# Two adapter layers on one core: the second column group of layer 1 as split fp32r products

**Profile.** How to read it: one execution, slowest core, us unless ns; L and a number is a source line. 1 busy time by engine, 2 the same in 40 slices (tenths; PEclk the granted TensorE clock), 3 DMA queues, 4 the chain that set the end, 5 groups by cost and what they waited for, 6 DMA issues and landing times.

```text
span 151.0 us, 2884 instructions
## 1 busy us (share of the span) xinstructions
PE 145.0 (96%) x938; PEld 131.7 (87%) x938; DVE 78.2 (52%) x175; ACT 44.8 (30%) x106; POOL 59.1 (39%) x102
## 2 busy tenths in 40 slices
PE   6999799999999999999999999999999999999990
PEld 5689689999898999989898999999899989898860
DVE  2655604649185356433851673457355525555841
ACT  3077802741055115130523153013201320224300
POOL 3000105302861393048603890488239125950500
PEclk9999999999999999999999999999999999999999
DMA  4999999968994758183928383748016001500322
GB/s 88 395 392 381 412 399 412 415 198 352 419 411 120 289 174 310 20 322 114 346 55 312 117 342 79 319 126 365 0 77 196 4 10 64 201 12 0 140 66 77
DMA packets 9055, 32.21 MB, mean 213 GB/s; under 512 B 1296, under 2 KB 1616, under 8 KB 6992
## 3 DMA queue, kind: packets, MB, share of 16 engines
q1 hardware_dynamic: 6160, 23.82, 42.6%
q0 software_dynamic: 2400, 7.87, 14.2%
q10 hardware_dynamic: 480, 0.33, 0.7%
HBM read 27.82 MB, written 4.19 MB: 212 GB/s over the span
## 4 chain that ended last, share of the span: by engine, by line
PE 95%; DVE 1%; issue 0%; ACTq 0%; ACT 0%
PE PA L486 46%; PE PB L527 9%; PE PB L528 8%; PE PB L529 8%; PE PB L538 5%; PE PA L436 4%; PE PB L429 3%; PE PB L547 2%; PE PB L546 2%; PE PA L528 1%; PE PA L527 1%; PE PA L529 1%; PE PB L476 1%; PE PB L436 1%; DVE o_tok L731 0%
## 5 line engine op out<-in xcount | busy, mean ns | idle before, releaser
L486 PE MATMUL PA<-xx,w_raw 128*128 x512 | 71.2, 298 | 0.8 <-ACT xx L354 0.8
L486 PEld LDWEIGHTS PA<-xx,w_raw 128*128 128x128 f32 x512 | 69.2, 191 | 3.0 <-issue 1.2
L309 POOL DMA_INDIRECT out<-o_tok,rows x14 | 16.1, 1148 | 47.1 <-DVE o_tok L731 46.8
L691 DVE TENSOR_TENSOR xx<-PA,xx 128x256 f32 (+4 forms) x32 | 15.4, 482 | 30.2 <-PE PA L486 29.9
L304 POOL CAST a_parts<-a_slots 128x128 fp32r x64 | 23.0, 403 | 8.8 <-issue 8.8
L527 PE MATMUL PB<-w_hi,own 128*128 128x512 f32 x56 | 22.0, 393 | 0.0
L528 PE MATMUL PB<-w_lo,own 128*128 128x512 f32 x56 | 21.9, 391 | 0.0
L529 PE MATMUL PB<-w_hi,own 128*128 128x512 f32 x56 | 21.8, 390 | 0.0
L294 POOL DMA_INDIRECT b_raw<-lora_b,lora_rows x16 | 17.0, 1064 | 4.6 <-issue 4.6
L731 DVE TENSOR_TENSOR o_tok<-PB,bias_sb 128x512 f32<-128x512 f32 x14 | 9.6, 687 | 14.8 <-PE PB L547 14.7
L376 ACT ACTIVATE h_low<-PB 64x256 f32<-64x256 f32 x8 | 3.0, 381 | 46.7 <-PE PB L538 46.7
(11 more groups left out here) (98 smaller groups left out, 117.9 us busy)
## 6 DMA issues: line engine op xcount, KB each, us to landing
w_raw<-weights SPq DMA_DIRECT2D x15, 1024.0 KB, 6.7
w_raw<-x SPq DMA_DIRECT2D x7, 512.0 KB, 6.7
w_raw<-weights SPq DMA_DIRECT2D x4, 256.0 KB, 6.3
w_raw<-w SPq DMA_DIRECT2D x1, 1024.0 KB, 10.1
w_raw<-lora_a SPq DMA_DIRECT2D x1, 1024.0 KB, 12.3
w_raw<-x SPq DMA_DIRECT2D x2, 256.0 KB, 9.2
bias_sb<-bias SPq DMA_DIRECT2D x1, 256.0 KB, 13.5
b_raw<-lora_b,lora_rows POOLq DMA_INDIRECT x16, 5.9
```

The costliest lines, as they stand in the source:

```text
L309: pool.indirect_dma_start(out, bass.IndirectOffsetOnAxis(ap=rows[:, t:t + 1], axis=0), o_tok[:, t % NO, :], None).then_inc(o_out[t % NO], 16)
L486: return pe.matmul(banks(ob // 2)[:, ob % 2, 0:n], w_raw[:, item(v) % NW, c, P * ob:P * ob + P], xx[:, c, bass.ds(at, n)], start=(c == 0), ...
L691: dve.tensor_tensor(xx[:, obs, bass.ds(to, n)], banks(h)[:, :, 0:n], xx[:, obs, bass.ds(at, n)], ALU.add)\
```

**Timings so far.**

| | before |
|---|---|
| median of 3 runs, us | 153.0 |
| profiled execution, its own time, us | 152.84 |
| its span in the trace, us | 151.0 |
| TensorE matmul busy (PE) | 145.0 us, 96% |
| VectorE busy (DVE) | 78.2 us, 52% |
| ScalarE busy (ACT) | 44.8 us, 30% |
| GpSimd busy (POOL) | 59.1 us, 39% |
| chain that ended last, share of PE | 95% |
| mean granted TensorE clock | 0.998 |

**Task.**

```python
# x: (64, 32, 512); weight: (16, 512, 512); W: (512, 512); lora_As: (32, 512, 16); lora_Bs: (32, 16, 512)
def _L0_cond_ref(x, adapter_ids, weight):            # layer 1 of the kernel
    w = weight[adapter_ids]                          # one of 16 matrices for each of 64 sequences
    return jnp.einsum('bsi,boi->bso', x, w)

def _L1_cond_ref(x, adapter_mapping, W, b, lora_As, lora_Bs):   # layer 2 of the kernel
    base_out = jnp.einsum('bti,oi->bto', x, W) + b
    lora_h = jnp.einsum('bti,bir->btr', x, lora_As[adapter_mapping])
    lora_out = jnp.einsum('btr,bro->bto', lora_h, lora_Bs[adapter_mapping])
    return base_out + lora_out * SCALING             # SCALING = 2.0

x = x + _L0_cond_ref(x, itok_B_0_15, L0_cond_weight)
x = x + _L1_cond_ref(x, itok_B_0_23, L1_cond_W, L1_cond_b, L1_cond_lora_As, L1_cond_lora_Bs)
```

**Modification.** Window 1 (`IN_PARTS = 1`, 224 columns) is no longer multiplied in fp32. ScalarE and VectorE split its weights (16 blocks of 128 x 128, in four pieces by output block) and its 224 columns of x (4 chunks) into high and low fp32r parts; they are kept in `own` and in the tensor of `b_hi` and `b_lo`, which layer 2 uses only later. TensorE then issues for each output block and chunk one matmul of the high weights with both parts of x (448 columns) and one of the low weights with the high part of x (224 columns, added to the first 224 of the 448). VectorE adds both halves of the result to `xx` in two operations for each pair of banks, where it had one. The slot of window 1's weights is free for the next load once the low parts are written, and no longer after the matmuls. Apart from that, VectorE makes the low part of `own` for tiles 0 and 1 ahead of its copies to rank of that visit, where it came behind them.

```diff
--- before.py
+++ after.py
@@ -48,6 +48,9 @@
 RANKS_AT_ONCE = 4
 RANK_BY_POOL = (3, 7)
 RANK_BY_DVE = tuple(r for r in range(B // 2) if r // RANKS_AT_ONCE % 2 == 1 and r not in RANK_BY_POOL)
+
+
+IN_PARTS = 1
 
 
 def item(v):
@@ -113,8 +116,11 @@
         a_slots = sb("a_slots", [P, SLOTS, C, 2, R], f32r)
         a_parts = sb("a_parts", [P, 2, C, 2, 2, HALF], f32r)
         b_raw = sb("b_raw", [P, NB, D])
-        b_hi = sb("b_hi", [P, 2, D], f32r)
-        b_lo = sb("b_lo", [P, 2, D], f32r)
+        b_parts = sb("b_parts", [P, 2 * 2, D], f32r)
+        b_hi, b_lo = b_parts[:, 0:2, :], b_parts[:, 2:4, :]
+        win_hi = own[:, 1, :, :, :].rearrange("p c h t -> p c (h t)")
+        win_lo = b_parts[:, :, :]
+        win_x = own[:, 0, :, :, 0:CAPS[IN_PARTS] * T]
         h_low = sb("h_low", [HALF, 2 * P])
         h_sum = sb("h_sum", [HALF, 2 * P])
         h_all = sb("h_all", [HALF, 2 * P])
@@ -148,7 +154,9 @@
         w1_hi_ready, w1_lo_ready = sem("w1_hi_ready"), sem("w1_lo_ready")
         x_turned, raw_by_act, raw_by_dve = sem("x_turned"), sem("raw_by_act"), sem("raw_by_dve")
         ranks_by_act, ranks_by_dve, ranks_by_pool = sem("ranks_by_act"), sem("ranks_by_dve"), sem("ranks_by_pool")
-        mm_half, x1_ready = sem("mm_half"), sem("x1_ready")
+        mm_half, x1_part_ready, x1_ready = sem("mm_half"), sem("x1_part_ready"), sem("x1_ready")
+        win_hi_ready, win_lo_ready = sem("win_hi_ready"), sem("win_lo_ready")
+        win_x_hi_ready, win_x_lo_ready = sem("win_x_hi_ready"), sem("win_x_lo_ready")
         own_hi_ready, own_lo_ready = sem("own_hi_ready"), sem("own_lo_ready")
         a_turned, a_hi_ready, a_lo_ready, a_dealt = sem("a_turned"), sem("a_hi_ready"), sem("a_lo_ready"), sem("a_dealt")
         b_hi_ready, b_lo_ready = sem("b_hi_ready"), sem("b_lo_ready")
@@ -191,6 +199,11 @@
             by_slot = PB[:, C - 1 - k, :].rearrange("p (c s r) -> p s c r", c=C, r=R)
             return by_slot, a_slots[:, P // R * k:P // R * k + P // R, :, 0, :], a_slots[:, P // R * k:P // R * k + P // R, :, 1, :]
 
+        def have_ranks(eng, need):
+            eng.wait_ge(ranks_by_act, need - up_to(need, RANK_BY_DVE) - up_to(need, RANK_BY_POOL))
+            eng.wait_ge(ranks_by_dve, up_to(need, RANK_BY_DVE))
+            eng.wait_ge(ranks_by_pool, up_to(need, RANK_BY_POOL))
+
         def pairs(h):
             return h[:, :].rearrange("p (j t) -> p j t", j=2)
 
@@ -230,6 +243,8 @@
                     sp.wait_ge(w1_lo_ready, 2)
                 elif i - NW == A_ITEM:
                     sp.wait_ge(a_turned, A_GROUPS)
+                elif i - NW == item(IN_PARTS):
+                    sp.wait_ge(win_lo_ready, C)
                 elif i >= NW:
                     sp.wait_ge(mm_half, 2 * window_of(i - NW) + 2)
 
@@ -379,6 +394,15 @@
                     act.wait_ge(tile_done, 2 * g)
                 act.activation(h_parts[0:HALF, :], h_own[:, :], ACT.Copy).then_inc(h_hi_ready, 1)
 
+            def split_window(ob):
+                obs = slice(P * ob, P * ob + P)
+                act.wait_ge(w_in[item(IN_PARTS) % NW], 16)
+                act.activation(win_hi[:, :, obs], w_raw[:, item(IN_PARTS) % NW, :, obs], ACT.Copy).then_inc(win_hi_ready, 1)
+
+            def split_window_x(at):
+                have_ranks(act, ranks_for(IN_PARTS))
+                act.activation(win_x[:, :, 0, :], xx[:, :, bass.ds(at, widest(IN_PARTS) * T)], ACT.Copy).then_inc(win_x_hi_ready, 1)
+
             row = {}
 
             def know_rows(r):
@@ -397,6 +421,8 @@
                 if v >= 0:
                     if v >= LAG and v % 2 == 0:
                         split_own((v - LAG) // 2)
+                    if v == IN_PARTS - 1:
+                        split_window_x(load_values(act, "from_", T_FROM + IN_PARTS, 1, GAP * T, (GAP + B - 1) * T)[0])
                     if v == LAG - 1:
                         split_w1(0)
                 while asked < ranks_for(min(v + 2, NA - 1)):
@@ -405,6 +431,9 @@
                             know_rows(asked)
                         own_rank(asked, row[asked])
                     asked += 1
+                if v == IN_PARTS - 1:
+                    for ob in range(C):
+                        split_window(ob)
                 if v == LAG - 1:
                     split_w1(1)
                 if v == LAG - 1:
@@ -476,18 +505,13 @@
                     mm = pe.transpose(PB[:, C - 1 - k, P * c:P * c + P], w_raw[:, A_ITEM % NW, k, P * c:P * c + P], ident)
                 mm.then_inc(a_turned, 1)
 
-            def have_ranks(need):
-                pe.wait_ge(ranks_by_act, need - up_to(need, RANK_BY_DVE) - up_to(need, RANK_BY_POOL))
-                pe.wait_ge(ranks_by_dve, up_to(need, RANK_BY_DVE))
-                pe.wait_ge(ranks_by_pool, up_to(need, RANK_BY_POOL))
-
             def product(v, at, ob, c):
                 n = widest(v) * T
                 return pe.matmul(banks(ob // 2)[:, ob % 2, 0:n], w_raw[:, item(v) % NW, c, P * ob:P * ob + P],
                                  xx[:, c, bass.ds(at, n)], start=(c == 0), stop=(c == C - 1))
 
             def first_window(at):
-                have_ranks(ranks_for(0))
+                have_ranks(pe, ranks_for(0))
                 for c in range(2):
                     pe.wait_ge(w_first[c], 16)
                     for ob in range(C):
@@ -501,16 +525,39 @@
                         mm.then_inc(mm_half, 1)
 
             def window(v, at):
-                have_ranks(ranks_for(v))
+                have_ranks(pe, ranks_for(v))
                 pe.wait_ge(w_in[item(v) % NW], 16 * (item(v) // NW) + 16)
+                for ob in range(C):
+                    if ob % 2 == 0:
+                        pe.wait_ge(x1_ready, 2 * v + ob // 2 - 1)
+                    for c in range(C):
+                        mm = product(v, at, ob, c)
+                    if ob % 2 == 1:
+                        mm.then_inc(mm_half, 1)
+
+            def window_in_parts(v):
+                n = widest(v) * T
+                pe.wait_ge(win_x_lo_ready, 1)
+
+                def high_with_both(ob, c):
+                    to = PA[:, ob, 0:2 * n].rearrange("p (h t) -> p h t", h=2)
+                    return pe.matmul(to, win_hi[:, c, P * ob:P * ob + P], win_x[:, c, :, :], start=(c == 0), stop=(c == C - 1))
+
+                def low_with_high(ob, c):
+                    return pe.matmul(PA[:, ob, 0:n], win_lo[:, c, P * ob:P * ob + P], win_x[:, c, 0, :], start=False, stop=False)
+
                 for ob in range(C):
                     if v == LAG - 1 and ob >= 2:
                         turn_a(2 * ob - 4)
                         turn_a(2 * ob - 3)
                     if ob % 2 == 0:
                         pe.wait_ge(x1_ready, 2 * v + ob // 2 - 1)
-                    for c in range(C):
-                        mm = product(v, at, ob, c)
+                    pe.wait_ge(win_lo_ready, ob + 1)
+                    high_with_both(ob, 0)
+                    low_with_high(ob, 0)
+                    for c in range(1, C):
+                        low_with_high(ob, c)
+                        mm = high_with_both(ob, c)
                     if ob % 2 == 1:
                         mm.then_inc(mm_half, 1)
 
@@ -554,6 +601,8 @@
                     at = load_values(pe, f"from{v}_", T_FROM + v, 4, GAP * T, (GAP + B - 1) * T)
                 if v == 0:
                     first_window(at[0])
+                elif v == IN_PARTS:
+                    window_in_parts(v)
                 else:
                     window(v, at[v % 4])
                 if v == LAG:
@@ -691,6 +740,27 @@
                 dve.tensor_tensor(xx[:, obs, bass.ds(to, n)], banks(h)[:, :, 0:n], xx[:, obs, bass.ds(at, n)], ALU.add)\
                     .then_inc(x1_ready, 1)
 
+            def take_x1_parts(v, h, to, at):
+                n, obs = widest(v) * T, slice(2 * h, 2 * h + 2)
+                dve.wait_ge(mm_half, 2 * v + h + 1)
+                dve.tensor_tensor(xx[:, obs, bass.ds(to, n)], banks(h)[:, :, 0:n], xx[:, obs, bass.ds(at, n)], ALU.add)\
+                    .then_inc(x1_part_ready, 1)
+                dve.wait_ge(x1_part_ready, h + 1)
+                dve.tensor_tensor(xx[:, obs, bass.ds(to, n)], banks(h)[:, :, n:2 * n], xx[:, obs, bass.ds(to, n)], ALU.add)\
+                    .then_inc(x1_ready, 1)
+
+            def split_window(ob):
+                obs = slice(P * ob, P * ob + P)
+                dve.wait_ge(win_hi_ready, ob + 1)
+                dve.tensor_tensor(win_lo[:, :, obs], w_raw[:, item(IN_PARTS) % NW, :, obs], win_hi[:, :, obs], ALU.subtract)\
+                    .then_inc(win_lo_ready, 1)
+
+            def split_window_x(at):
+                have_ranks(dve, ranks_for(IN_PARTS))
+                dve.wait_ge(win_x_hi_ready, 1)
+                dve.tensor_tensor(win_x[:, :, 1, :], xx[:, :, bass.ds(at, widest(IN_PARTS) * T)], win_x[:, :, 0, :], ALU.subtract)\
+                    .then_inc(win_x_lo_ready, 1)
+
             def split_own(g):
```

(16 more changed lines are left out.)

**Outcome.** Run time went down by 0.65%.

The kernel takes 152.09 us (median of 20 runs, 151.68 to 152.49) where the kernel before took 152.99 us (20 runs): a ratio of 0.9935, 95% interval 0.9918 to 0.9953. That is 0.9 us, small and clear of noise.

What follows compares the result with a forecast made beforehand. TensorE was taken to bound the kernel from end to end, busy for 96% of the span. From 153.0 us, 0.8 saved in window 1 and 0.1 added for a new wait gave 152.3 us, range 151.6 to 154.0.

Steps and rivals of the forecast that it cites:

- the cost of the new window: Window 1, TensorE: 16 fp32r matmuls of 448 columns at 0.205 us and 16 of 224 at 0.12, 5.2 us.
- TensorE's queue in window 1 is what counts: Whole kernel: the change is worth what it takes out of TensorE's queue, 0.8 us, less any new wait.
- The cost of the fp32 window: Window 1 before the change: 16 fp32 products, two records each, 32 x 0.187 = 6.0 us of TensorE.
- The strongest way to the other side: Window 1: 224-column fp32r matmuls run at fp32 pace, window 9.2 us, kernel 156.2 us; chance about one in five.
- The second addition on the way to layer 2: VectorE, before the first tile's operand: costs 0.65 us, moving copies to rank gives 0.53 back; 0.1 us wait may appear.
- a little slack: Before layer 2: low part ready at 37.41 us, taken by TensorE at 37.56, read as hardly any slack.
- the splits fall into idle time: Ahead of window 1: splits fit where VectorE idles 5.1 us up to 23.18 and ScalarE 6.7 up to 25.55.
- earlier loads change nothing: Weight loads after window 1's slot is freed: loading earlier gains nothing, since TensorE hardly waits for weights.

**Why the prediction was right.**

The forecast was 152.3 us in a range of 151.6 to 154.0; the kernel took 152.09 us where it had taken 152.99, ratio 0.9935 (0.9918 to 0.9953). The mechanism was right; one term of the sum, the cost of the new window, was off in size. **The main cause:** TensorE is the engine that sets the end (96% busy before), and window 1 as pairs of fp32r matmuls of 448 and 224 columns costs it 0.313 us for each of its 16 products where the fp32 product cost 0.378. That is 1.0 us less in TensorE's queue, of which 0.1 us went to a longer wait in front of layer 2. With the window put back to fp32, its results added in one operation again and both splits and the new order of VectorE kept, the kernel took 153.15 us where the kernel before took 153.25 on the same chip, 1.0004 (0.999 to 1.0019): the gain is that time.

- **That TensorE's queue in window 1 is what counts** held. The stretch from layer 1's first product to layer 2's first matmul fell from 20.00 to 19.10 us, and from there to the last matmul it was 109.01 and 108.99.
- **The cost of the new window**, put at 16 x (0.205 + 0.12) = 5.2 us, was mis-sized: the spacings are 0.21 and 0.10, so 16 x 0.313 = 5.0 us. The 0.12 came from matmuls of 256 columns and was taken for a floor; 224 columns behind one of 448 went in 0.10. The saving in the window was therefore 1.0 us and not 0.8, which is what the forecast was off by: it had the kernel 0.7 us faster, and it was 0.9.
- **The cost of the fp32 window**, 0.187 us for each of 32 records of 224 columns, held but for 1%: the starts of the records are 0.189 us apart (eight from 28.47 to 29.98), 6.05 us for the window in place of 6.0. With fp32 put back, the row of 40 records that holds eight of these and the 32 of window 2 was 6.88 us long, as before. The Trainium skill, page "FP8 and Floating Point Precision", section "TensorE Precision Notes", says that true fp32 takes four passes through the array. The trace agrees within 2%: at the granted clock of 1.00, the 2.4 GHz level, 224 columns at one a cycle are 0.093 us (an estimate), four times that is 0.373, and the product took 0.378.
- **The strongest way to the other side**, an fp32r matmul under 256 columns at the pace of fp32, did not happen. It would have made 0.37 us of each 0.10, and 156.2 us of the kernel. No row of the kernel before had such a matmul, so the doubt was a fair one, but the first trace after settles it.
- **The second addition on the way to layer 2 (0.65 us), nearly paid back by making the low part of `own` ahead of the copies to rank (0.53 us)**, held almost to the number: the gap in TensorE's weight loads in front of layer 2 grew from 0.09 to 0.20 us, where the forecast had a wait of 0.1. What it read as a little slack was none. The low part was ready at 37.41 us before the change and TensorE's first matmul with it came at 37.56, but the same 0.15 lies between the two after it (36.75 and 36.90), where TensorE waits: it is the time from the end of VectorE's instruction to the start of the matmul. TensorE was waiting there already, which the window in fp32 with the new order confirms: from that row of 40 records to layer 2 it took 6.58 us, 0.12 less than before. With the copies to rank put ahead of the low part again, TensorE idled 0.48 us, this piece of the way was 0.54 us longer, and the kernel took 152.75 us, against 153.25 on the same chip 0.9984 of before (0.9962 to 1.0006). The reordering is thus worth about 0.1 us where there is one addition; with two it keeps them from eating more than half of the gain.
- **That the splits fall into idle time** held in the main, but with less room than the idle times of 5.1 and 6.7 us suggested. They cannot start before window 1's weights arrive (21.78 us), and two pieces sit ahead of window 0's first addition. In the traces of four variants of the kernel that keep the splits, the weights came 0.35 us later, as counted from layer 1's first product, and a gap opens in TensorE's weight loads in front of window 1: 0.2 us in three, which cost 0.07 us, and 0.35 with the window in fp32, which cost 0.23. In the trace of the changed kernel it does not open. No edit decides this and the forecast did not look at it; why the weights came earlier there is open.
- **That earlier loads change nothing** held. With the slot freed late again the kernel took 152.31 us, against the same 153.25 a ratio of 0.9954 (0.9928 to 0.998), and both stretches stayed within 0.1 us (19.17 us to layer 2 and 108.98 from there), though DMA moved 309 GB/s in place of 417 from 32 to 38 us.

**What to carry to other kernels.**

Where TensorE is busy throughout, price a change of its operands by the spacing of starts in the trace, times the count, and check which chain of side work the new operands pass through: here an addition of 0.6 us came into a chain with nothing to spare, and 0.54 us more of it would have come back as a wait if nothing had been moved behind it. A gap between an operand's ready time and its matmul is not slack by itself: here 0.15 us lay between the two even where TensorE waited. Splitting fp32 into parts paid less than the column count (three for four) promises: a quarter of the 6.05 us would be 1.5, and the window lost 1.0. About 0.3 us of that came from streaming both parts of x behind one set of weights, as the window with three separate matmuls of 224 columns took 1.41 us for each output block where the pairs took 1.34.

**What the runs showed of the hardware beyond that.**

Two engines took turns. VectorE wrote the low parts of window 1's weights in four equal pieces. The first three took 0.69, 0.68 and 0.68 us, the last one 1.77. It began at 24.85 us, while GpSimd was adding the identity to `w_raw`:

```profile
24.44 1.64 POOL L304 TENSOR_TENSOR w_raw<-w_raw,cst 128x512 f32<-128x512 f32 x1 [6.99 <-DMA w_raw<-w]
...
24.85 1.77 DVE L755 TENSOR_TENSOR b_parts<-w_raw,own 128x512 fp32r<-128x512 f32 x1
```

VectorE's third piece ran from 24.25 us, so it was under way when GpSimd's addition began, and it was not slowed; the addition took 1.64 us in place of 1.27 in the kernel before. VectorE's fourth piece then ended at 26.62 us, 0.54 after GpSimd's end at 26.08. So neither ran at half pace: it looks as if each waited for the one that had begun. All five traces with the splits show the same (1.76 to 1.79 us for the fourth piece, 1.61 to 1.70 us for GpSimd), whatever the order of VectorE or the products of TensorE. In the kernel before, an addition by VectorE with one operand in PSUM overlapped the same GpSimd instruction, and took the 0.69 us that the addition ahead of it had taken alone:

```profile
24.25 1.27 POOL L289 TENSOR_TENSOR w_raw<-w_raw,cst 128x512 f32<-128x512 f32 x1 [7.10 <-DMA w_raw<-w]
...
24.94 0.69 DVE L691 TENSOR_TENSOR xx<-PA,xx 128x512 f32 x1 [1.06 <-PE PA L486]
```

This fits what the Trainium skill, page "GPSIMD Engine Reference", section "Specifications", says: GpSimd shares its SBUF interfaces with VectorE, and they contend when a VectorE instruction has two SBUF inputs, as this subtraction has. No run moved the one away from the other, so the cause stays argued and not shown. TensorE shows no wait for it here, but it took about 1.1 us of VectorE's time ahead of window 1's results.
